# Narrower TensorE tiles for the pair products and for the top layers of a recommendation model

## What was changed

U's product of a field is written as two matmuls of 64 weight columns, each into 64 of the 128 output partitions, so that a plain quad has eight matmuls in place of four. A product of layer 1 or 2, on 128 rows by 128 columns of weights, is written as four matmuls of 32 columns, each into 32 output partitions. The same moving data, the same order of the steps and the same waits remain, also in the last group's layers behind the loop.

```diff
+COLS = 2 * E
...
-                return pe.matmul(ps, w1_sb[:, t, m * P:(m + 1) * P], z_t[:, z_slot(g, t), :],
-                                 start=start, stop=stop)
+
+                for at in range(0, P, E):
+                    mm = pe.matmul(ps[at:at + E, :], w1_sb[:, t, m * P + at:m * P + at + E], z_t[:, z_slot(g, t), :],
+                                   start=start, stop=stop)
+                return mm
+
+            def layer2(ps, m, k):
+                for at in range(0, P, E):
+                    mm = pe.matmul(ps[at:at + E, :], w2_sb[:, k, m * P + at:m * P + at + E], h1_sb[:, k, :],
+                                   start=(k == 0), stop=(k == N_M1 - 1))
+                return mm
...
-                    mm = pe.matmul(shared_ps[:], w2_sb[:, k, m * P:(m + 1) * P], h1_sb[:, k, :],
-                                   start=(k == 0), stop=(k == N_M1 - 1))
+                    mm = layer2(shared_ps[:], m, k)
...
                     for r in range(FPC):
-                        mm = pe.matmul(u_ps[:, half_banks(n, r), :], w_sb[E * r:E * r + E, q * P:(q + 1) * P],
-                                       e_t[E * r:E * r + E, e_slot(g, QUADS[q][0]), :], start=True, stop=True)
+                        for at in range(0, P, COLS):
+                            mm = pe.matmul(u_ps[at:at + COLS, half_banks(n, r), :],
+                                           w_sb[E * r:E * r + E, q * P + at:q * P + at + COLS],
+                                           e_t[E * r:E * r + E, e_slot(g, QUADS[q][0]), :], start=True, stop=True)
...
-                    mm = pe.matmul(tail_layer2_ps(m), w2_sb[:, k, m * P:(m + 1) * P], h1_sb[:, k, :],
-                                   start=(k == 0), stop=(k == N_M1 - 1))
+                    mm = layer2(tail_layer2_ps(m), m, k)
```

## The program it belongs to

```python
e = stack([tbl_f[ids[:, f]] for f in range(40)], axis=1)      # 2048 x 40 x 32
I, J = triu_indices(40, k=1)                                  # 780 pairs
z = einsum('bke,kef,bkf->bk', e[:, I], W, e[:, J])            # W: 780 x 32 x 32
h = concatenate([z, dense_ctx], axis=1)                       # 2048 x 796
h = maximum(h @ W_top1 + b_top1, 0)                           # 796 -> 512
h = maximum(h @ W_top2 + b_top2, 0)                           # 512 -> 256
y = h @ W_top3                                                # 256 -> 1
```

## The kernel as it stood

| what | value |
|---|---|
| time, median of 3 runs | 653.39 us (651.76 to 654.53) |
| profiled execution, its own time | 654.41 us |
| its span in the profile | 652.6 us |
| TensorE matmul busy (PE) | 621.9 us, 95% |
| VectorE busy (DVE) | 549.7 us, 84% |
| ScalarE busy (ACT) | 151.4 us, 23% |
| U, plain (L986) | 205.3 us in 1440 records |
| adds (L998) | 193.2 us in 1600 records |
| layer 1 into `shared_ps` (L894) | 93.9 us in 190 records |
| layer 2 (L946) | 23.8 us in 48 records |
| U, diagonal (L980) | 23.6 us in 568 records |
| granted TensorE clock, mean | 0.989 |

### One profiled run, no edit

How to read it: one execution, slowest core, us unless ns; L and a number is a source line. 1 busy time by engine, 2 the same in 40 slices (tenths; PEclk the granted TensorE clock), 3 DMA queues, 4 the chain that set the end, 5 groups by cost and what they waited for, 6 DMA issues and landing times. The chain is left out here.

```text
span 652.6 us, 12174 instructions
## 1 busy us (share of the span) xinstructions
PE 621.9 (95%) x5242; PEld 188.4 (29%) x5242; DVE 549.7 (84%) x530; ACT 151.4 (23%) x136; POOL 441.2 (68%) x455
## 2 busy tenths in 40 slices
PE   9779989999989999999999999999999999999998
PEld 5213222222222222222222322322222222222333
DVE  7678999998888998799988998788998877888751
ACT  5536667800012620542010000000010000000003
POOL 6777777777777777777777777777777777740000
PEclk9788999999999999999999999999999999999999
DMA  6421610020011010001021000000011000000000
GB/s 206 150 70 38 243 47 14 14 79 15 14 22 22 16 46 14 15 14 46 13 53 24 15 14 14 14 15 14 13 19 26 15 15 15 14 10 1 1 1 0
DMA packets 19590, 22.69 MB, mean 35 GB/s; under 512 B 8632, under 2 KB 16392, under 8 KB 19280
## 3 DMA queue, kind: packets, MB, share of 16 engines
q0 software_dynamic: 14336, 7.37, 7.4%
q1 hardware_dynamic: 5040, 14.27, 6.5%
q10 hardware_dynamic: 160, 0.28, 0.1%
HBM read 21.04 MB, written 0.06 MB: 32 GB/s over the span
## 5 line engine op out<-in xcount | busy, mean ns | idle before, releaser
L853 DVE TENSOR_TENSOR prod<-u_ps,e_t 128x1024 f32<-128x1024 f32 x400 | 470.7, 1219 | 75.4 <-PE u_ps L986 47.2
L639 POOL DMA_INDIRECT rows<-tables,ids_sb x448 | 440.4, 983 | 137.8 <-issue 135.9
L986 PE MATMUL u_ps<-e_t,w_sb 32*128 32x512 f32 x1440 | 205.3, 639 | 15.4 <-DVE prod L853 14.1
L998 PE MATMUL z_ps<-prod,ones 128*32 128x512 f32 x1600 | 193.2, 599 | 0.0
L986 PEld LDWEIGHTS u_ps<-e_t,w_sb 32*128 32x128 f32 x1440 | 56.7, 183 | 147.8 <-DVE prod L853 121.0
L894 PE MATMUL shared_ps<-z_t,w_sb 128*128 128x512 f32 x190 | 93.9, 617 | 0.0
L998 PEld LDWEIGHTS z_ps<-prod,ones 128*32 128x32 f32 x1600 | 41.9, 109 | 137.0 <-DVE prod L853 72.4
L921 PE MATMUL shared_ps<-onehot,tab 125*32 125x512 bf16 x1074 | 72.5, 397 | 8.3 <-ACT e_t L661 4.6
L805 DVE TENSOR_SCALAR onehot<-idh,row_no 125x2048 bf16<-125x2048 f16 (+1 forms) x79 | 56.0, 732 | 4.5 <-PE shared_ps L921 4.5
L689 ACT COPY z_t<-z_ps 128x512 f32<-128x512 f32 x28 | 16.4, 584 | 184.7 <-PE z_ps L998 184.7
L720 ACT ACTIVATE far<-idh,row_no 125x2048 f16<-125x2048 f16 (+1 forms) x25 | 48.8, 1951 | 13.0 <-PE shared_ps L921 12.0
(11 more groups left out here) (50 smaller groups left out, 106.7 us busy)
## 6 DMA issues: line engine op xcount, KB each, us to landing
rows<-tables,ids_sb POOLq DMA_INDIRECT x448
idh<-ids_half SPq DMA_DIRECT2D x10, 512.0 KB
w_sb<-w SPq DMA_DIRECT2D x1, 1792.0 KB
w_sb<-w_int SPq DMA_DIRECT2D x1, 1152.0 KB, 7.2
w_sb<-w_int SPq DMA_DIRECT2D x1, 896.0 KB, 8.5
z_t<-z_t SPq DMA_DIRECT2D x48, 16.0 KB
w_sb<-hot_tables SPq DMA_DIRECT2D x1, 640.0 KB, 7.0
w_sb<-w_int SPq DMA_DIRECT2D x1, 640.0 KB, 6.3
```

The source lines that it names most:

```text
L639: pool.indirect_dma_start(out=rows[:, slot, t, :], out_offset=None, in_=tables, in_offset=bass.IndirectOffsetOnAxis(ap=ids_sb[:, at:at + 1 ...
L853: dve.tensor_tensor(prod[:, n % PROD_SLOTS, 2 * half:2 * half + 2, :], u_ps[:, bank:bank + 2, :], e_i, ALU.mult).then_inc(s_prod, 1)
L986: mm = pe.matmul(u_ps[:, half_banks(n, r), :], w_sb[E * r:E * r + E, q * P:(q + 1) * P], e_t[E * r:E * r + E, e_slot(g, QUADS[q][0]), :], ...
L998: mm = pe.matmul(z_ps[E * unit:E * unit + E, :], ones[:, E - FPC - FPC * pos:2 * E - FPC - FPC * pos], prod[:, n % PROD_SLOTS, unit, :], s ...
```

## Timing with the edit

Change in run time: +0.26%.

The new kernel takes 655.25 us, median of 20 runs (652.68 to 657.82), against 653.87 us for the kernel before in 20 runs (651.76 to 654.59): a ratio of 1.0026 with a 95% interval of 1.0014 to 1.0037. So it is a little slower, where 648.8 us was forecast. The profiled execution took 656.79 us, with a span of 655.0 us.

The account below looks back on a forecast made before the run. The prediction took TensorE to bound the kernel where the change acts. Savings of 3.6 us from the layers and 1.8 us from U, less 0.8 us, made 4.6 us and a forecast of 648.8 us, range 644.0 to 653.2 us.

Parts of the forecast that it names:

- TensorE bounds the kernel where the change acts: In the plain stretches TensorE's records follow with hardly a gap; only about 14 us of waits, for VectorE's products, precede U's matmuls.
- Layers 1 and 2 become what an add is, 1.92 to 1.86 us: In the loop's some 60 stretches of two layer products, each falls from 1.92 to about 1.86 us, saving 3.6 us.
- U goes from 1.07 to 1.06 us: U's 180 plain quads, as eight pieces for four, each take 1.06 us in place of 1.07, saving 1.8 us.
- 0.8 us goes into VectorE's stages: Where VectorE also builds one-hot tiles, a faster TensorE only waits longer, so about 0.8 us of the saving is lost.
- a longer stagger of U's pieces, to 1.12 us a quad: Narrower pieces delay U's end, costing 9.0 us against 3.6 saved, ending at 658.8 us; slower by over 0.5%: chance 0.08.

## Looking back

### Why the prediction was wrong

**The main cause.** The new kernel is slower because TensorE's reports of finished work (the rises of a semaphore) come up to 2.2 us late while sixteen small copies are in flight, in one burst in each of groups 1 to 3, and VectorE and then TensorE itself wait for them. The copies spread the last z tile of a group over the partitions; the change does not touch them. With them left out the new kernel takes 648.85 us in place of 655.25 us; the old kernel without them takes 653.58 us, against 653.87 us with them. The 6.4 us are near the 6.85 us that the same quads fall behind the old kernel in the three bursts in the trace; the profiled run, at 656.79 us, is 1.5 us above the median, so the two need not agree closely. Without the copies the change made the kernel 653.58 - 648.85 = 4.7 us shorter, and the interaction took that and 1.4 us to 1.7 us more.

**"TensorE bounds the kernel where the change acts": right, but read too narrowly.** TensorE's records follow one another without a gap, but only as long as its reports reach VectorE at once. The cycle U, product on VectorE, next U leaves little slack: where VectorE had waited for a U in the new kernel, it mostly started 0.2 us or less after U's shown end, and the next U needs the first half of that product, which takes 1.2 us. A report that is 2 us late makes a hole of 1.55 us in TensorE. Where the copies run, the kernel before had no such hole, so its trace couldn't tell what one would cost. The Trainium skill, page "Perfetto Trace Analysis", section "Tensor Engine Instruction (MATMUL, LD_WEIGHTS)", says that the end of a matmul in the profile is estimated, and that the report is pushed when PSUM has acknowledged all writes. No run here shows that acknowledgement; the trace has U's shown end at 347.82 us, the rise of its semaphore at 349.87 us and the start of VectorE, which waits for it, at 349.95 us.

**"Layers 1 and 2 become what an add is, 1.92 to 1.86 us": right.** Two layer-1 products took 1.86 us from start to start after the change, which over some 60 stretches is the 3.6 us on paper.

**"U goes from 1.07 to 1.06 us": right in direction, too small.** It measured 1.04 us, with a mean weight load of 129 ns in place of 183 ns. That is 180 x 0.03 = 5.4 us on paper in place of 1.8 us. The Trainium skill, page "TensorE: Matmul & The Clock Gate", section "Measured speedup vs the span model", puts some 4 ns on each further tile, so eight tiles would be about 16 ns slower than four, by estimate from that page. Here they were 30 ns faster; the measurement decides.

**"0.8 us goes into VectorE's stages": far too small.** In the first group, where VectorE also builds one-hot tiles, even the kernel without copies gained nothing: the same quads ran from 68.09 to 186.34 us before (118.25 us) and from 66.78 to 185.43 us after (118.65 us). In the last group, from the first quad behind the last one-hot tiles, it gained 2.5 us: with the copies left out of both kernels, the same quads ran from 481.31 to 628.22 us in the old one and from 478.30 to 622.67 us in the new one. Of 9.0 us on paper (3.6 and 5.4), 4.7 us arrived with the copies out of the way. That this is so near the forecast 4.6 us, and the time of 648.85 us so near the forecast 648.8 us, is luck: two mis-sized terms cancel.

**The failing step is the one that isn't in the sum.** The forecast was 3.6 us from the layers, 1.8 us from U, 0.8 us lost, and all that is left reaching the end of the kernel. It let everything that the change doesn't touch go on as before, without a term for the wait between a finished U and VectorE. The one way to a slower kernel that it named was a longer stagger of U's pieces, to 1.12 us a quad. That did not happen. What happened was a collision with transfers that the diff leaves alone and that had cost the old kernel nothing that can be measured; it cost the new one 6.4 us.

**What the runs say of the mechanism, and what stays open.** It is not the bytes alone: with the same 256 KB a burst moved in four copies in place of sixteen, the new kernel took 648.73 us. It is not the longer instruction stream alone: without the copies the new kernel has the same 59 instruction fetches, and takes 648.85 us. It is not a wait for the copied data: TensorE was never idle before the products that read it. And it is not VectorE: in every trace it started 0.02 to 0.19 us after the semaphore rose. U's pieces alone are enough to make the kernel slower, 656.02 us; the layers' pieces alone took 653.43 us with single runs up to 658.73 us, and reports up to 1.13 us late. Sixteen transfers keep the burst going for 11 us, four for about 3 us, and each raises a semaphore of its own; but the four also go to other partitions and do not spread the tile, so the runs do not separate number, duration and shape. The Trainium skill, page "DMA: Bandwidth & Descriptors", section "Why a DMA increments its semaphore by 16 and not by 1", says that a transfer on the hardware queues raises its semaphore by 16 in all, by single steps of the DMA engines that it uses and by the rest at once. The trace, in which part of these records are missing, holds 39 to 67 such rises in a burst of sixteen copies and 44 to 64 in one of four, so it doesn't tell how many there were. That these reports and TensorE's stand in each other's way is a guess; no run shows the path on which they would meet. Nor is it settled whether the number of TensorE's instructions or the tile shape exposes it: with U cut along the batch, as many instructions on the old shape, the time was 656.01 us, but only one report of a U was over 0.45 us late in its trace.

### What to carry to other kernels

A saving on the engine that bounds a kernel is worth nothing while another engine waits for its reports: look at who starts after it, and how long after the shown end, in the stretches where small transfers are in flight. When a change makes every step shorter in the timeline and the kernel is not faster, put the starts of the same work side by side in both traces; where the lag jumps, look at what all the other queues do at that time. And a burst of many small copies that costs nothing today is worth another look before the engine beside it is tuned: here the change gained 0.7% with four copies in place of sixteen. Those four did not move the rows that the layer needs, so they show what the sixteen cost, and a merged copy that does the whole work has not been run.

### What was not expected of the hardware

- While sixteen copies of 16 KB were in flight, TensorE's reports rose up to 2.22 us after the shown end of the work; with four copies of 64 KB, or none, 0.43 us at most.
- A tiling of eight 32x64 pieces runs 0.03 us shorter than one of four 32x128 pieces and 0.05 us shorter than one of sixteen 32x32 pieces (1.04, 1.07 and 1.09 us), so of the three that were measured the middle one is the fastest.
